# A state-space layer computed transposed, with a cross block in place of its state, and 64-row products put side by side

## The edit

The tails of the experts and the products for A and B now alternate between row halves 0 to 63 and 64 to 127. The weights of the tail are loaded twice in the order that this needs, and the padding with zeros is gone.

In the state-space layer, z and y are computed with channels on partitions. The state is replaced by a third block of 128 x 128 scores (second tile against first), with its own decays. Squares are summed by TensorE against a column of ones. The convolution of B and C is scaled on ScalarE and added on GpSimd, not done on VectorE. The program ahead of the loop and in it is reordered, and the loop goes by heads.

```diff
@@ experts and A, B @@
-        RW = 2 * EXP_HID + NFB * P
+        W13 = 2 * EXP_HID + TAIL
+        RW = W13 + NFB * P
...
                 for hb in range(2):
-                    for j in range(NFB):
-                        mm = te.matmul(ps[:, 2 * (e % 2) + hb, 0:HALF_SLOTS], ew2[e % 2][:, j, :],
-                                       eh[:, e % 2, j, HALF_SLOTS * hb:HALF_SLOTS * (hb + 1)],
-                                       start=(j == 0), stop=(j == NFB - 1))
-                    mm.then_inc(s_eop, 1)
+                    for j in range(NFB - 1):
+                        te.matmul(ps[:, 2 * (e % 2) + hb, 0:HALF_SLOTS], ew2[e % 2][:, j, :],
+                                  eh[:, e % 2, j, HALF_SLOTS * hb:HALF_SLOTS * (hb + 1)],
+                                  start=(j == 0), stop=False)
+                for hb in range(2):
+                    r = tail_rows(1 - hb)
+                    te.matmul(ps[:, 2 * (e % 2) + hb, 0:HALF_SLOTS], ew2[e % 2][r, NFB - 1, :],
+                              eh[r, e % 2, NFB - 1, HALF_SLOTS * hb:HALF_SLOTS * (hb + 1)],
+                              start=False, stop=True).then_inc(s_eop, 1)
...
-            for k in range(4):
-                r = half_rows(k)
+            for k in range(2):
                 for i in range(4):
...
+                    for half in range(2):
+                        r = half_rows(2 * half)
+                        mm = te.matmul(ps[:, 4 + k + 2 * half, P * i:P * (i + 1)], l1w[r, 2, pair, :],
+                                       wT[r, WO1 + P * pair:WO1 + P * (pair + 1)], start=True, stop=True)
@@ state-space layer, ScalarE @@
+            def bc_taps_out(c):
+                act.wait_ge(s_bcp, c + 1)
+                if c:
+                    act.wait_ge(s_convb, c)
+                a.activation(xc[:, 2, CHUNK * c:CHUNK * (c + 1)], ps[:, 6, :], ACT.Identity,
+                             bias=cols[:, 5:6], scale=cols[:, 17:18])
+                for j in range(1, 4):
+                    ins = a.activation(tap2[:, j - 1, :], ps[:, 6, :], ACT.Copy, scale=cols[:, 17 - j:18 - j])
+                ins.then_inc(s_tap, 1)
...
+            def decays_out(u):
+                act.wait_ge(s_lp, u + 1)
+                if u >= 4:
+                    act.wait_ge(s_yq, (u - 4) // 2 + 1)
+                a.activation(mring[:, u % 4], ps[:, 4 + u % 2, 0:3 * P].rearrange("p (k t) -> p k t", k=3),
+                             ACT.Exp).then_inc(s_le, 1)
@@ state-space layer, GpSimd @@
+            def bc_conv(c):
+
+                pool.wait_ge(s_tap, c + 1)
+                acc = xc[:, 2, CHUNK * c:CHUNK * (c + 1)].rearrange("p (b t) -> p b t", b=2)
+                for j in range(1, 4):
+                    src = tap2[:, j - 1, :].rearrange("p (b t) -> p b t", b=2)
+                    ins = g.tensor_tensor(acc[:, :, j:SEQ], acc[:, :, j:SEQ], src[:, :, 0:SEQ - j], ALU.add)
...
+            bc_conv(0)
+            bc_conv(1)
             pool.wait_ge(s_a, 1)
             decay_matrices(0)
+            bc_conv(2)
             decay_matrices(1)
...
+            bc_conv(3)
@@ state-space layer, VectorE @@
-            taps(0, 2)
-            for c in (1, 2):
-                for k in range(3):
-                    taps(c, k)
+            taps(1, 1)
...
+            taps(2, 0)
+            for u in range(N_HEADS3 * BATCH):
+                b, h = divmod(u, N_HEADS3)
+                decayed_scores(u)
+                if h == 0 and b:
+                    add_d(b - 1)
+                if h == 1 and b in (0, 1, 2):
+                    taps((2, 3, 3)[b], (1, 0, 1)[b])
@@ state-space layer, TensorE @@
+            def decays(u):
+
+                b, h = divmod(u, N_HEADS3)
...
                 for i in range(2):
+                    te.matmul(ps[:, bank, P * i:P * (i + 1)], lmat[:, b % 2, i, h, :], tri[:], start=True, stop=True)
+                te.matmul(ps[:, bank, 2 * P:3 * P], d_a[:, 2 * b + 1, h:h + 1].broadcast_to([P, P]), tri[:],
+                          start=True, stop=True).then_inc(s_lp, 1)
...
+            def y_pair(b, k):
...
+                for blk, lo in [(0, 0), (1, P), (2, P)]:
+                    for half in range(2):
+                        h = 2 * k + half
+                        x = xend[:, b % 2, h, :] if blk == 2 else xs[:, 2 * b + blk, h, :]
+                        mm = te.matmul(ps[HEAD3 * half:HEAD3 * (half + 1), ssd_bank(b), at + lo:at + lo + P],
+                                       x, mring[:, (N_HEADS3 * b + h) % 4, blk, :], start=(blk < 2), stop=(blk != 1))
+                mm.then_inc(s_yq, 1)
+
+            def square_sums(b):
...
+                        mm = te.matmul(ps[:, 3, t:t + 1], sqT[:, b % 2, k, P * i:P * (i + 1)],
+                                       ones[:, 0:1], start=(k == 0), stop=(k == 1))
...
-            def first_state(b):
...
-            def state_y(b):
...
-            def y_transpose(b):
```

More of the change, by code:

```diff
@@ L248, in build @@
         s_kf = sem("ssm_spectrum_ready")
-        RW = 2 * EXP_HID + NFB * P
[L253 to L257, removed]
+        W13 = 2 * EXP_HID + TAIL
+        RW = W13 + NFB * P
+        ew13 = [carve(A, RW * r, W13) for r in range(2)]
+        ew2 = [carve(A, RW * r + W13, NFB, P) for r in range(2)]
+        disp = carve(A, 2944, 4, EXPERTS, CAP)
+        comb = carve(A, 5504, 4, EXPERTS * CAP)
+        eh = carve(A, 8064, 2, NFB, SLOTS)
         eoT = carve(A, 13440, BATCH, EXPERTS, CAP)
@@ L914, in _ @@
             xnT_out(3)
[L915 to L928, removed]
@@ L940, in _, with bc_silu @@
-            for c in range(NC):
+            def bc_silu(c):
                 t = slice(CHUNK * c, CHUNK * (c + 1))
-                for k in range(3):
[L943 to L960, removed]
+                act.wait_ge(s_convb, c + 1)
+                a.activation(xc[0:NSTATE, 2, t], xc[0:NSTATE, 2, t], ACT.Silu).then_inc(s_bc, 1)
+                a.activation(cT[0:NSTATE, t], xc[NSTATE:P, 2, t], ACT.Silu).then_inc(s_bc, 1)
+            def z_out(n):
+                c, k = divmod(n, 2)
+                act.wait_ge(s_z, n + 1)
+                a.activation(szT[:, k, CHUNK * c:CHUNK * (c + 1)], ps[:, n % 4, :], ACT.Silu).then_inc(s_sz, 1)
@@ new lines, in _ @@
+            ln_apply(5, 0)
+            ln_apply(5, 1)
+            xT_out(6, 0)
+            ln_apply(5, 2)
+            xT_out(6, 1)
+            x_raw_out(0, 0)
+            ln_apply(5, 3)
+            xT_out(6, 2)
+            x_raw_out(0, 1)
+            xT_out(6, 3)
+            bc_taps_out(0)
+            x_raw_out(1, 0)
+            x_raw_out(1, 1)
+            bc_taps_out(1)
+            act.wait_ge(s_hd, 16 * N_HD)
+            a.activation(hd[:, 2, :], hd[:, 0, :], ACT.Exp).then_inc(s_ea, 1)
@@ new lines, in _ @@
+            act.wait_ge(s_sp1, 1)
+            a.activation(d_n, d_n, ACT.Exp).then_inc(s_actc, 1)
+            act.wait_ge(s_actc, 1)
+            a.activation(d_l, d_n, ACT.Ln, bias=1.0).then_inc(s_sp2, 1)
+            for c in (2, 3):
+                x_raw_out(c, 0)
+                x_raw_out(c, 1)
+                bc_taps_out(c)
+            bc_silu(0)
+            x_silu(0)
+            for n in range(4):
+                z_out(n)
+            bc_silu(1)
+            x_silu(1)
+            for n in range(4, 2 * NC):
+                z_out(n)
@@ L962, in squares @@
             def squares(b):
                 act.wait_ge(s_yg, b + 1)
[L965 to L975, removed]
@@ L977, in decays_out @@
-            def decays_out(p):
-                act.wait_ge(s_lp, p + 1)
-                if p >= 3:
-                    act.wait_ge(s_yq, p - 2)
-                a.activation(mring[:, p % 3], ps[:, 4 + p % 2, :].rearrange("p (h k t) -> p h k t", h=2, k=2),
-                             ACT.Exp).then_inc(s_le, 1)
-            decays_out(0)
-            decays_out(1)
-            for p in range(2 * BATCH):
-                b, half = divmod(p, 2)
-                if half == 0:
-                    act.wait_ge(s_stp, b + 1)
-                    a.activation(state[0:NSTATE, b % 2], ps[0:NSTATE, 6, 0:D_INNER], ACT.Copy).then_inc(s_st, 1)
-                if p + 2 < 2 * BATCH:
-                    decays_out(p + 2)
-                if p == 8:
-                    convolved(3)
-                if half and b:
+                if b >= 2:
+                    act.wait_ge(s_ssp, b - 1)
@@ L996, in _ @@
+                a.activation(sqT[:, b % 2], ygT[:, :, SEQ * b:SEQ * (b + 1)], ACT.Square).then_inc(s_sq, 1)
+            for u in range(N_HEADS3 * BATCH):
+                b, h = divmod(u, N_HEADS3)
+                if u == 12:
+                    x_silu(2)
+                    x_silu(3)
+                decays_out(u)
+                if h == 2 and b:
                     squares(b - 1)
-                if half == 0 and b >= 2:
-                    yT_out(b - 2)
+                if h == 3 and b in (5, 7):
+                    ln_apply(6, (b - 5) // 2)
@@ L1399, in add_d, with decayed_scores @@
```

(166 more changed lines are left out.)

258 lines of the change are left out of this document (110 added, 148 removed).

## What the kernel has to compute

```python
# layer 1, mixer: linear attention, 16 heads of 64
kv = jnp.einsum('bshd,bshe->bhde', k, v)
attn = jnp.einsum('bshd,bhde->bshe', q, kv) * scale
out = attn.reshape(B, S, H * Dk) @ W_o.T
...
# layer 1, experts: 8 experts, 448 hidden columns (3 x 128 + 64), 80 slots of each
h1 = jnp.einsum('ebcm,emh->ebch', dispatch, w1)
h3 = jnp.einsum('ebcm,emh->ebch', dispatch, w3)
expert_out = jnp.einsum('ebch,ehm->ebcm', jax.nn.silu(h1) * h3, w2)
final = jnp.einsum('ebcm,bsec->bsm', expert_out, combine_mask)
...
# layer 3, mixer: state-space layer, 4 heads of 64, 64 states
zxbcdt = u @ W_in.T
z, xBC = zxbcdt[..., :256], zxbcdt[..., 256:640]
dt = jax.nn.softplus(zxbcdt[..., 640:] + dt_bias)
xc = lax.conv_general_dilated(xBC..., conv_w, ...)      # 4 taps, each channel by itself
xBC = _silu(xc.transpose(0, 2, 1) + conv_b)             # x (256), B (64), C (64)
...
Y_diag = jnp.einsum('bcln,bcsn,bchls,bcshp->bclhp', Cr, Br, L, xs)
states = jnp.einsum('bchl,bcln,bclhp->bchpn', decay_states, Br, xs)
...
Y_off = jnp.einsum('bcln,bchpn,bchl->bclhp', Cr, states, state_decay_out)
y = (Y_diag + Y_off) + x * D[:, None]
y = y * _silu(z)
y = y * lax.rsqrt(jnp.mean(y * y, axis=-1, keepdims=True) + EPS) * norm_w
return y @ W_out.T
```

## The kernel as it stood

| | |
|---|---|
| time, median of 3 runs | 550.51 us (549.28 to 551.5) |
| the profiled execution | 549.79 us, its span 548.1 us |
| busy: TensorE products, weight loads | 460.4 us (84%), 351.7 us (64%) |
| busy: VectorE, ScalarE, GpSimd | 329.9 (60%), 222.0 (41%), 206.1 us (38%) |
| chain that ended last | TensorE 62%, VectorE 19%, ScalarE 7%, GpSimd 6% |
| mean granted TensorE clock | 0.896 of full speed |

### One profiled run, no edit

One profiled execution on the slowest core, in us unless ns is written; L12 is line 12 of the kernel. 1 busy time (PEld: TensorE's weight loads), 2 busy tenths in 40 slices (PEclk: granted clock), 3 DMA queues, 4 the chain that ended last, 5 costly groups with the idle time before them and its releaser, 6 DMA issues.

```text
span 548.1 us, 7440 instructions
## 1 busy us (share of the span) xinstructions
PE 460.4 (84%) x2563; PEld 351.7 (64%) x2563; DVE 329.9 (60%) x872; ACT 222.0 (41%) x442; POOL 206.1 (38%) x272
## 2 busy tenths in 40 slices
PE   4778899899775999999999997872699597989992
PEld 2457569477664776666666894571556385878772
DVE  1887955499428763333332157876849879465584
ACT  2334543873240463333332220055358713272434
POOL 2795883000225790000000125873403134653534
PEclk9999999999956999999999998895669859797797
DMA  7920002100000000221110000000000000000002
GB/s 144 244 44 2 0 2 68 34 1 2 1 0 0 2 0 2 70 80 54 50 51 2 0 1 0 1 2 0 0 2 0 0 0 2 1 0 2 1 2 77
DMA packets 22718, 12.93 MB, mean 24 GB/s; under 512 B 5644, under 2 KB 22424, under 8 KB 22680
## 3 DMA queue, kind: packets, MB, share of 16 engines
q1 hardware_dynamic: 22680, 12.45, 9.0%
HBM read 11.40 MB, written 1.05 MB: 23 GB/s over the span
## 4 chain that ended last, share of the span: by engine, by line
PE 62%; DVE 19%; ACT 7%; POOL 6%; issue 4%; DMA 1%; SPq 1%; POOLq 0%; ACTq 0%; DVEq 0%
PE ps L1746 6%; PE ps L1771 6%; DVE arena_b L1346 5%; PE ps L1774 5%; PE ps L1799 3%; PE ps L1722 3%; PE ps L1595 3%; PE ps L1637 3%; PE ps L1602 3%; PE ps L1655 2%; PE ps L1645 2%; POOL rstd L552 2%; PE ps L2000 2%; PE ps L1941 2%; PE ps L1821 2%
## 5 line engine op out<-in xcount | busy, mean ns | idle before, releaser
L550 POOL TENSOR_SCALAR nmr<-mv 128x4 f32<-128x4 f32 x32 | 7.7, 240 | 208.0 <-DVE mv L1076 206.9
L1248 DVE TENSOR_TENSOR arena_a<-ps,arena_b 128x320 f32<-128x320 f32 (+1 forms) x64 | 31.4, 492 | 65.1 <-PE ps L1774 55.5
L869 ACT ACTIVATE arena_b<-ps 128x320 f32<-128x320 f32 (+1 forms) x64 | 27.8, 435 | 59.8 <-PE ps L1771 59.8
L1771 PE MATMUL ps<-arena_b,arena_a 128*128 128x320 f32 x128 | 45.5, 437 | 2.0 <-DVE arena_a L1248 1.0
L1081 DVE TENSOR_SCALAR x_tok<-x_tok,mv,rstd 128x128 f32<-128x128 f32 x72 | 33.3, 522 | 19.7 <-POOL nmr L553 19.6
L1071 DVE TENSOR_TENSOR x_tok<-ps,x_tok 128x512 f32<-128x512 f32 x20 | 13.6, 679 | 38.2 <-PE ps L1799 20.1
L1746 PE MATMUL ps<-arena_a 128*128 128x320 f32 x128 | 35.9, 433 | 0.6 <-DVE arena_a L1248 0.6
L552 POOL TENSOR_TENSOR rstd<-rstd,mhalf 128x4 f32<-128x4 f32 x32 | 34.6, 1081 | 2.7
L1346 DVE SCALAR_TENSOR_TENSOR arena_b<-arena_a,cols,arena_b 128x510 f32<-128x510 f32 (+2 forms) x36 | 34.8, 966 | 1.3
L621 POOL TENSOR_TENSOR arena_a<-arena_a 128x640 f32<-128x640 f32 x16 | 27.5, 1753 | 19.2 <-DVE arena_a L1221 15.8
L728 ACT ACTIVATE x_tok<-x_tok,nmr,rstd 128x128 f32<-128x128 f32 x56 | 23.2, 482 | 26.0 <-POOL nmr L553 26.0
(11 more groups left out here) (279 smaller groups left out, 1091.5 us busy)
## 6 DMA issues: line engine op xcount, KB each, us to landing
arena_a<-in_L_ffn_w SPq DMA_DIRECT2D x16, 192.0 KB, 3.0
arena_a<-in_L_ffn_w SPq DMA_DIRECT2D x8, 224.0 KB, 2.4
x_tok<-in_L_attn_x SPq DMA_DIRECT2D x4, 256.0 KB, 7.6
out<-x_tok SPq DMA_DIRECT2D x4, 256.0 KB, 2.3
arena_a<-in_L_ffn_w SPq DMA_DIRECT2D x2, 256.0 KB, 6.7
arena_a<-in_L_attn_W_q SPq DMA_DIRECT2D x1, 512.0 KB, 5.3
arena_a<-in_L_attn_W_k SPq DMA_DIRECT2D x1, 512.0 KB, 6.6
arena_a<-in_L_attn_W_v SPq DMA_DIRECT2D x1, 512.0 KB, 6.3
```

What stands on the lines that cost most here:

```text
L869: a.activation(esil[dst, n % 2, :], ps[src, 4 + n % 2, 0:HALF_SLOTS], ACT.Silu).then_inc(s_sil, 1)
L1248: v.tensor_tensor(eh[r, e % 2, j, HALF_SLOTS * hb:HALF_SLOTS * (hb + 1)], ps[r, (6 if full else 4) + m % 2, 0:HALF_SLOTS], esil[r, m % 2, ...
L1771: te.matmul(ps[:, 4 + n % 2, 0:HALF_SLOTS], ew13[e % 2][:, P * j:P * (j + 1)], rhs, start=True, stop=True).then_inc(s_eh1, 1)
```

## A guess before measuring

TensorE was taken to bound the experts and the loop, with VectorE full ahead of the loop. 550.5 - 4.3 (experts) - 1.7 (A and B) - 6 (loop) + 2 (ahead of it) = 540.5 us, range 531 to 549.

## Measured

The kernel now needs 0.98% more time.

The changed kernel takes 555.98 us (median of 5 runs, 554.59 to 557.33), the kernel before 550.51 us (549.15 to 552.53): a ratio of 1.0098, with a 95% interval of 1.0065 to 1.0131. It is slower by about 1%.

A forecast was written before the change was run, and what follows sets the result against it.

The forecast's parts named there:

- 1 to 3 us lost: Ahead of the state-space loop: ScalarE's 16 tap copies (+9.2 us) set the loop's start; no gain, or 1 to 3 us lost.
- The loop gains 6 us from the shorter round trip: In the state-space loop: a shorter round trip through the state saves 0.8 us of each sequence, -6 us.
- TensorE's work in the loop: In the state-space loop: cheaper y passes against a third decay block and column sums; TensorE gains almost nothing.
- One of eight products is hidden, 4.3 us: Experts' second products: tails in opposite row halves overlap, saving 0.54 us for each of 8 experts, -4.3 us.
- About 1.7 us: A and B products of the mixer before the experts: 32 passes overlap in row halves, about -1.7 us.
- The slower side: State-space layer: ScalarE's queue and GpSimd's convolutions delay the loop 8 us, ring stalls add 6.4: 559 us; slower given 0.12.
- a loss of 2 us: Ahead of the state-space loop: the +2 us entered in the sum, where 1 to 3 us lost was thought possible.

## Looking back

### Why the prediction was wrong

The prediction was 540.5 us, faster by 10; the kernel takes 555.98 us, slower by 5.5.

**The main cause of the outcome** is the convolution of B and C that went from VectorE to ScalarE and GpSimd. With that one part put back on VectorE, and all the rest of the change kept, the kernel took 541.75 us, 0.9905 of the kernel before (0.9863 to 0.9948), and the stretch of layer 3 ahead of the loop 40.5 us instead of 54.1. The same part alone, put into the kernel before, made that stretch 7.1 us longer; its time, 1.0037 of the kernel before (0.9993 to 1.0081), does not show a loss by itself.

**The step that failed** is the one that weighed ScalarE's longer queue against VectorE's relief ahead of the loop and put "1 to 3 us lost". It counted instructions only: 16 copies of 0.58 us, 9.2 us more for ScalarE. ScalarE's busy time there rose by 5.6 us, from 32.89 to 38.48, one reason being that four of the 16 copies take the place of four that it made before. What the step passed over, the diff says in two lines: the copies have one set of buffers, and ScalarE may write the next set only when GpSimd has added the last, once with decay matrices in between. ScalarE's two waits of 2.77 and 5.77 us are that. A second set of buffers, with the same work, took the stretch from 54.1 to 47.9 us: about 6 us of waiting. The remaining 7.4 us to 40.5 were not taken apart. The twelve further copies keep ScalarE busy for 7.4 us; and TensorE, idle behind the waits, ran its last eight products for z in 6.21 us at a granted clock of 0.60, where they took 3.70 us at 1.00 with the convolution on VectorE.

The step also took VectorE's relief as a gain that could only be lost to ScalarE. The relief had no value: in the new order VectorE had 15.48 us with nothing to do there, and with the four convolutions put back it was busy for 18.70 of the last 19.30 us and the stretch was shorter all the same. That the net size came out close (50.3 to 54.1 us) is luck: the rest of the change, which was given no gain there, makes the stretch 9.8 us shorter, and this part makes it 13.6 us longer.

**"The loop gains 6 us from the shorter round trip"** failed too. The loop took 79.0 us against 80.4, and that is no measure of the round trip, since the clock differed (0.89 and 0.78 granted). No run shows the 6 us: with the convolution of B and C moved and all else as in the kernel before, the old loop took 70.4 us at a granted clock of 0.97, less than any loop of the new order (73.8 to 81.7 us at 0.87 to 0.90). TensorE's work in the loop was as forecast, about the same as before: busy time times granted clock, an estimate, gives 59.8 us against 57.5. What held the first three sequences was VectorE, 25.50 us busy of 28, with convolutions of x in its queue between the products that TensorE waits for. With these moved ahead of the loop, the loop took 73.8 us at a clock of 0.90; the kernel took 549.52 us, 1.0079 of the kernel before, with an interval (1.0042 to 1.0116) that overlaps the one of the changed kernel (1.0065 to 1.0131). The forecast read TensorE's share of the loop from a stretch in the middle, where no convolution is left.

**"One of eight products is hidden, 4.3 us"** was mis-sized: 0.14 us for each expert, 1.1 us in all. That opposite row halves overlap was right (the products for A and B, 32 passes, went from 3.50 to 2.06 us). But the gain was read from a row in which all passes use half the array. Between full-height products the switch costs: the four passes of the tails take 0.74 us and not 0.54, and the next two 0.73 and not 0.54. TensorE's weight loads show where: ahead of full-height passes the load starts about 0.27 us before the product, under the one in front (217.98 against 218.25 us in the kernel before); the load for the tail starts with its product, at 218.31 us, after 0.44 us in which no load ran. The Trainium skill says so: "TensorEngine Tiling (Array Packing)", section Key Properties, has a change of the tiling mode drain TensorE. This trace agrees, with 0.2 us on either side.

**"About 1.7 us" for the products of A and B** came to 0.9, because ScalarE's four copies behind the products (2.05 us) became the limit.

**The stretch behind the loop** wasn't in the sum and grew by 2.3 us. With the old order of its products put back it took 31.6 us instead of 33.0: 1.4 us are two waits of TensorE for copies that it had just made necessary, at an end where nothing else is left to do. The rest wasn't taken apart; the sums of squares, 0.79 us in the chain there, are new in it.

The slower side was seen with its mechanism half right: it named ScalarE's queue and GpSimd's convolutions, by contention with VectorE rather than by the buffer between them, and was given 12%. The row behind it was misread: in the kernel before, the VectorE instruction of 2.27 us ran beside GpSimd's decay matrices, for GpSimd convolves nothing there.

That the kernel with B and C back on VectorE comes out at 541.75 us, near the forecast of 540.5, does not bear out the sum: the gain lies ahead of the loop, where the sum had a loss of 2 us, while the experts brought 1.1 us and not 4.3, and the 6 us of the round trip are not shown.

### What to carry to other kernels

Work moved to two engines in a row brings a buffer between them; with one set of it, the two take turns, and every other item in the second one's queue delays the first. Before moving work off a full engine, look whether that engine will still be full in the new order: here it had 15 us to spare. A price read where all passes use half the array does not hold for a few such passes between full ones.

### What the runs showed of the hardware that was not expected

- The granted clock of TensorE weighs as much as the change in these traces: a loop of the same 424 passes took 80.4 us at 0.78 and, with one convolution fewer on VectorE, 70.4 us at 0.97. In the first, TensorE had been busy for 1.78 of the 7 us ahead of it; in the second, for 6.13. Beside the experiments the kernel before took 549.19 to 551.27 us in its executions at a mean granted clock of 0.896, and 542.76 to 546.63 us in those at 0.908 to 0.917. Its trace is one of the former, so the stretches above make the loss look smaller than it is beside the latter.
- GpSimd and VectorE slow each other: VectorE's product of 384 columns took 526 ns at least and 1804 at most, the longest beside GpSimd's decay matrices. GpSimd's additions of 506 to 510 columns took 1.07 to 1.27 us while VectorE stood idle and 1.41 to 1.70 us beside a convolution of VectorE in the same trace. A VectorE instruction of a convolution took 2.27 us beside the decay matrices and 0.76 alone. The Trainium skill, "SBUF — State Buffer", section Who interferes with whom, has a VectorE instruction with two inputs in SBUF contend with a GpSimd instruction that reads SBUF, over ports that they share; these times agree with it.
- The very first products differ between executions: four passes of the first projection took 2.54 us in the trace of the changed kernel and 1.31 us in that of the kernel before, with a granted clock of 1.00 recorded for both. Why was not tried. It hides part of the 2.0 us that the experts and the products for A and B gained: layer 3 begins at 387.3 us in the one trace and at 386.7 us in the other.
